# A two-layer graph network kernel: another order in the edge stage's turn, carried values of a softmax by one operation, and a last stage that works in pairs of tiles

## What was changed

Three stages are touched.

Edge stage. DVE's two parts of a turn (`first`, `second`) become one (`turn`), placed behind the subtraction for the next block; within it the emptying of item 0's and item 1's banks comes earlier, before the rest of d and before the split of item 2. ACT's turn begins with the split of item 0, takes item 2's squares of the turn before into the middle, and splits item 3 before the squares of items 0 and 1. The rounded and the rest parts of the scores are now 32 rows apart, so that DVE can add them (a new operation, 16x512 once a turn) before they are stored; ACT evacuates 16 rows instead of 32, and the stored scores have 16 rows.

Softmax stage. The additions of the two parts of the scores fall away, with two of the loads. The second scan of each of the four carried scans becomes one `scalar_tensor_tensor` with `upto`, the running product of the "same target" flags along the row; two new scans and two new ACT operations make it. The load of the edge weights into `s_edge` waits for the maximum instead of for the exponentials.

Last stage. Transposes, evacuation, product and residual work on two tiles at a time (512 columns of one bank); the bias product comes first and is 512 columns wide.

```diff
-                    def first(b, s, q):
+                    def scores_sum(b, s, q):
+                        dve.wait_ge(a_shi, b + 1)
+                        wait_reuse(dve, a_sout[s % 2], 32 * used_before(q, s))
+                        nc.vector.tensor_tensor(sc[:, s % 2, :], sc_hi[:, :], bank[3][32:VR, :], ALU.add).then_inc(a_ssb, 1)
+
+                    def turn(b, s, q):
+                        started = not (isinstance(b, int) and b == 0)
+                        s_prev, q_prev = (s - 1) % SL, q - (1 if s == 0 else 0)
                         node_low(b, 0)
-                        if not (isinstance(b, int) and b == 0):
-                            node_rows_out(b - 1, (s - 1) % SL, q - (1 if s == 0 else 0), 3)
+                        if started:
+                            node_rows_out(b - 1, s_prev, q_prev, 3)
+                            scores_sum(b - 1, s_prev, q_prev)
                         node_low(b, 1)
+                        node_rows_out(b, s, q, 0)
                         dve.wait_ge(a_dhi, b + 1)
                         nc.vector.tensor_tensor(d_lo[:, :, :], d_t[:, s % 2, :, :], d_hi[:, :, :].bitcast(FP32), ALU.subtract
                                                 ).then_inc(a_dlo, 1)
-                        node_rows_out(b, s, q, 0)
...
                                                 ).then_inc(a_hlo, 1)
+                        node_rows_out(b, s, q, 1)
+                        node_low(b, 2)
                         dve.wait_ge(a_xhi, b + 1)
...
                         last.then_inc(a_xlo, 1)
-                        node_low(b, 2)
-                        node_rows_out(b, s, q, 1)
-
-                    def second(b, s, q):
                         dve.wait_ge(a_wps, b + 1)
...
-                    pipeline(dve, EB, SL, SL, [(SL + 1, first), (SL, diff), (0, indices), (SL + 1, second)])
+                    pipeline(dve, EB, SL, SL, [(SL, diff), (0, indices), (SL + 1, turn)])
...
                     def turn(b, s, q):
+                        started = not (isinstance(b, int) and b == 0)
+                        s_prev, q_prev = (s - 1) % SL, q - (1 if s == 0 else 0)
+                        node_high(b, 0)
                         act.wait_ge(a_dps, b + 1)
...
                         last.then_inc(a_dsb, 1)
-                        node_high(b, 0)
+                        if started:
+                            scores_out(b - 1, s_prev, q_prev)
+                            square(b - 1, s_prev, 2)
+                        node_high(b, 1)
                         act.wait_ge(a_dsb, b + 1)
                         wait_reuse(act, a_sps, b)
                         nc.scalar.activation(d_hi[:, :, :], d_t[:, s % 2, :, :], ACT.Copy).then_inc(a_dhi, 1)
-                        if not (isinstance(b, int) and b == 0):
-                            scores_out(b - 1, (s - 1) % SL, q - (1 if s == 0 else 0))
-                        node_high(b, 1)
...
-                        if not (isinstance(b, int) and b == 0):
-                            square(b - 1, (s - 1) % SL, 3)
                         act.wait_ge(a_xps, b + 1)
...
                         node_high(b, 2)
+                        if started:
+                            square(b - 1, s_prev, 3)
+                        node_high(b, 3)
                         square(b, s, 0)
-                        node_high(b, 3)
                         square(b, s, 1)
-                        square(b, s, 2)
...
-                    def run_scan(to, keep, data, flag, op, back):
+                    def run_scan(to, keep, data, flag, op, back, upto):
...
-                        link(nc.vector.tensor_tensor_scan(v(to), v(keep), v(data), carry[0:RP, 0:1], op, op1))
+                        link(nc.vector.scalar_tensor_tensor(to[0:RP, :], upto[0:RP, :], carry[0:RP, 0:1], to[0:RP, :], op, op1))
...
+                    nc.vector.tensor_tensor_scan(upto_p[0:RP, :], same_p[0:RP, :], same_p[0:RP, :], 1.0, ALU.mult, ALU.mult
+                                                 ).then_inc(s_upto, 1)
+                    nc.vector.tensor_tensor_scan(upto_n[0:RP, ::-1], same_n[0:RP, ::-1], same_n[0:RP, ::-1], 1.0, ALU.mult, ALU.mult
+                                                 ).then_inc(s_upto, 1)
+                    dve.wait_ge(s_upto, 2)
...
-                    for score, rest in ((s_self, self_lo), (s_edge, edge_lo)):
-                        link(nc.vector.tensor_tensor(score[0:SP_ROWS, :], score[0:SP_ROWS, :], rest[0:SP_ROWS, :], ALU.add))
...
-                    hold(sp, s_exp, 2, sp_gate)
+                    hold(sp, s_maxed, 1, sp_gate)
...
+                    def transpose_pair(g, r, q):
+                        if r % 2 == 1:
+                            pe.wait_ge(e_mix, g + 1)
+                            wait_reuse(pe, e_rt_sb, PU * q + r // 2 - 1)
+                            for k in range(2):
+                                for a in range(A):
+                                    last = nc.tensor.transpose(bank[r // 2 % 2][:, k * D + a * P:k * D + (a + 1) * P],
+                                                               mix[:, (r - 1) % 4 + k, a * P:(a + 1) * P], ident[:, :])
+                            last.then_inc(e_rt, 1)
+
+                    def project_pair(g, r, q):
+                        if r % 2 == 1:
+                            pe.wait_ge(e_rt_sb, PU * q + r // 2 + 1)
+                            wait_reuse(pe, e_y, PU * q + r // 2 - 3)
+                            to = bank[2 + r // 2 % 4]
+                            nc.tensor.matmul(to[:, :], ones3[:, :], bc_parts[:, :, :].rearrange("p k d -> p (k d)"),
+                                             start=True, stop=False)
+                            for k in range(2):
+                                for a in range(A):
+                                    last = nc.tensor.matmul(to[:, k * D:(k + 1) * D], rt[:, (r - 1) % 8 + k, a, :], wc[:, a, :],
+                                                            start=False, stop=k == 1 and a == A - 1)
+                            last.then_inc(e_o, 1)
+                    pipeline(pe, NT, U, 2, [(0, transpose_pair), (2, project_pair)])
...
+                            nc.scalar.activation(of_pair(rt, r, 8), bank[r // 2 % 2][:, :], ACT.Copy).then_inc(e_rt_sb, 1)
...
+                            nc.vector.tensor_tensor(y[:, s, t:t + 2, :].rearrange("p t d -> p (t d)"),
+                                                    xin[:, s, t:t + 2, :].rearrange("p t d -> p (t d)"),
+                                                    bank[2 + r // 2 % 4][:, :], ALU.add).then_inc(e_y, 1)
```

More of the change, by code:

```diff
@@ L38 @@
 LAST_BASE = N - BLK
+VR = 32 + 2 * H
 MEAN, DINV, SQ, LAST = D, D + 1, D + 2, D + 3
@@ L129, in build @@
         out_bias = sb("out_bias", [P, D])
-        bc_parts = sb("bc_parts", [3, D], BF16)
+        bc_parts = sb("bc_parts", [3, 2, D], BF16)
         ones3 = sb("ones3", [3, P], BF16)
-        v_diff = sb("v_diff", [P, A, 4 * H], FP32R)
-        v_dst = sb("v_dst", [P, A, 4 * H], FP32R)
+        v_diff = sb("v_diff", [P, A, VR], FP32R)
+        v_dst = sb("v_dst", [P, A, VR], FP32R)
         w1_sb = sb("w1_sb", [3, P])
@@ L197, in build @@
         a_sps = sem("a_sps")
+        a_shi = sem("a_shi")
         a_ssb = sem("a_ssb")
@@ L210, in build @@
             vtmp = sb("vtmp", [P, A, H, 2], stack=ph)
-            v_diff32 = sb("v_diff32", [P, A, 2 * H], stack=ph)
-            v_dst32 = sb("v_dst32", [P, A, 2 * H], stack=ph)
+            v_diff32 = sb("v_diff32", [P, A, VR], stack=ph)
+            v_dst32 = sb("v_dst32", [P, A, VR], stack=ph)
             att_t = sb("att_t", [P, 2, H, A], stack=ph)
@@ L236, in build @@
             w1_rest = sb("w1_rest", [3, P], FP32R, stack=ph)
-            sc = sb("sc", [4 * H, 2, BLK], stack=ph)
-            pre = sb("pre", [2, 2, BLK], stack=ph)
+            sc_pre = sb("sc_pre", [34, 2, BLK], stack=ph)
+            sc = sc_pre[0:2 * H, :, :]
+            pre = sc_pre[32:34, :, :]
+            sc_hi = sb("sc_hi", [2 * H, BLK], stack=ph)
             xn = sb("xn", [P, 4, TB, D], stack=ph)
@@ L615, in turn @@
                         pe.wait_ge(s_v, 2)
-                        to = bank[3][0:4 * H, :]
+                        to = bank[3][0:VR, :]
                         for a in range(A):
@@ L658, in scores_out @@
                         act.wait_ge(a_sps, b + 1)
-                        wait_reuse(act, a_sout[s % 2], 32 * used_before(q, s))
-                        nc.scalar.activation(sc[:, s % 2, :], bank[3][0:4 * H, :], ACT.Copy).then_inc(a_ssb, 1)
+                        wait_reuse(act, a_ssb, b)
+                        nc.scalar.activation(sc_hi[:, :], bank[3][0:2 * H, :], ACT.Copy).then_inc(a_shi, 1)
                     def turn(b, s, q):
+                        started = not (isinstance(b, int) and b == 0)
+                        s_prev, q_prev = (s - 1) % SL, q - (1 if s == 0 else 0)
+                        node_high(b, 0)
```

(71 more changed lines are left out.)

22 lines of the change are left out of this document (11 added, 11 removed).

## What the kernel has to compute

```python
def gat(x, src, dst, ...):              # every node also has an edge to itself
    h = einsum('nf,hfd->hnd', x, W)
    e = leaky_relu(a_s[:, src] + a_d[:, dst], 0.2)
    # per head: softmax of e over the edges of one target
    agg = sum_h gw[h] * segment_sum(h[h][src] * alpha[:, None], dst)
    return layernorm(agg + gw @ bias_gat + x) @ Wo.T + bo

def gcn(h, src, dst, edge_attr, ...):
    w = sigmoid(silu(edge_attr @ W1 + b1) @ W2 + b2)
    norm = dinv[row] * w * dinv[col]     # dinv = rsqrt(segment_sum(w))
    return segment_sum((h @ Wc)[row] * norm[:, None], col) + bc

x = layernorm(x + gat(x, ...))
x = layernorm(x + gcn(x, ...))
```

## Baseline

| | |
|---|---|
| time, median of three | 3383.16 us (3382.11 to 3383.3) |
| the profiled execution | 3381.8 us, span 3380.0 us |
| busy over the span | PE 2937.1 us (87%), DVE 2566.0 us (76%), POOL 1991.4 us (59%), ACT 1833.7 us (54%) |
| edge stage, 100 to 600 us (37 turns) | PE 475.20 us busy, ACT 401.20, DVE 370.72, POOL 308.67; granted clock 1.00; DMA share 0.82 |
| last stage, 2900 to 3300 us (about 277 tiles) | PE 400.00 us busy, DVE 354.70, ACT 312.50, POOL 290.52; granted clock 1.00; DMA share 0.72 |
| softmax stage | DVE from 719.6 to about 830 us; its longest wait is 15.31 us for the loads at the start |
| chain that ended last | PE 17% of the span, nearly all of it in the last stage's products and transposes |

### One profiled run, no edit

The page is one execution under the profiler, slowest core; times in us unless marked ns, Lnnn a source line. Parts: engine busy times, 40 slices in busy tenths (PEclk is TensorE's granted clock), DMA queues, the critical chain, the costliest instruction groups (busy, mean ns, idle before and its releaser), DMA issues. The chain is left out here.

```text
span 3380.0 us, 71079 instructions
## 1 busy us (share of the span) xinstructions
PE 2937.1 (87%) x16764; PEld 2387.1 (71%) x16764; DVE 2566.0 (76%) x6397; ACT 1833.7 (54%) x4488; POOL 1991.4 (59%) x2092
## 2 busy tenths in 40 slices
PE   6999999942999999999999967888865558999998
PEld 5777777731888888888888856777754545666665
DVE  6777777767677777777777757999975557888887
ACT  4878887841232323323323325777765556777777
POOL 6666666512355555555555555666657767777774
PEclk8999999975999999999999988999987778999999
DMA  7888888740122222222222217999968886777775
GB/s 235 273 280 282 275 279 277 276 130 30 35 63 63 64 61 66 64 63 63 60 67 65 63 39 275 338 338 340 337 244 216 231 216 185 217 218 219 219 217 193
DMA packets 266303, 606.56 MB, mean 179 GB/s; under 512 B 41671, under 2 KB 137561, under 8 KB 266116
## 3 DMA queue, kind: packets, MB, share of 16 engines
q1 hardware_dynamic: 199950, 466.77, 40.0%
q0 software_dynamic: 65856, 139.12, 16.0%
q10 hardware_dynamic: 438, 0.00, 0.0%
HBM read 410.46 MB, written 238.09 MB: 192 GB/s over the span
## 5 line engine op out<-in xcount | busy, mean ns | idle before, releaser
L1151 DVE SCALAR_TENSOR_TENSOR acc<-bank,beta_cols_sb,acc 128x256 f32<-128x256 f32 x1176 | 506.3, 478 | 286.0 <-PE bank L1217 269.1
L1215 PE MATMUL bank<-w_hi,hi 128*128 128x512 f32 x1568 | 616.0, 393 | 12.0 <-POOL lo L1050 12.0
L1217 PE MATMUL bank<-w_hi,lo 128*128 128x512 f32 x1568 | 612.1, 390 | 0.0
L1216 PE MATMUL bank<-w_lo,hi 128*128 128x512 f32 x1568 | 611.9, 390 | 0.0
L1678 POOL DMA_INDIRECT gin_e<-gcn_tab,lidx_e x392 | 410.3, 1047 | 149.3 <-issue 145.3
L1100 ACT ACTIVATE acc<-bank,beta_cols_sb 128x256 f32<-128x256 f32 x392 | 164.5, 473 | 567.3 <-PE bank L1217 556.2
L1699 PE MATMUL bank<-wc,rt_e 128*128 128x256 f32 x1568 | 404.8, 381 | 0.0
L1215 PEld LDWEIGHTS bank<-w_hi,hi 128*128 128x128 f32 x1568 | 295.1, 188 | 71.8 <-issue 12.2
L1217 PEld LDWEIGHTS bank<-w_hi,lo 128*128 128x128 f32 x1568 | 294.9, 188 | 61.5
L1216 PEld LDWEIGHTS bank<-w_lo,hi 128*128 128x128 f32 x1568 | 295.2, 188 | 59.7
L1067 POOL TENSOR_TENSOR grow<-grow,trows 128x1028 f32<-128x1028 f32 x49 | 118.2, 2413 | 354.8 <-DVE grow L1174 307.3
(11 more groups left out here) (257 smaller groups left out, 7856.2 us busy)
## 6 DMA issues: line engine op xcount, KB each, us to landing
node_tab<-nrow SPq DMA_DIRECT2D x98, 520.0 KB, 3.6
rin<-node_tab SPq DMA_DIRECT2D x98, 520.0 KB, 6.5
x_tab<-xo SPq DMA_DIRECT2D x98, 520.0 KB, 4.9
xn<-in_x SPq DMA_DIRECT2D x98, 512.0 KB, 4.6
xin<-in_x SPq DMA_DIRECT2D x98, 512.0 KB, 7.1
x1in<-x_tab SPq DMA_DIRECT2D x98, 512.0 KB, 4.7
out_x<-xo_e SPq DMA_DIRECT2D x98, 512.0 KB, 2.7
gcn_tab<-trow SPq DMA_DIRECT2D x49, 520.0 KB, 4.6
```

The costliest lines, as they stand in the source:

```text
L1151: nc.vector.scalar_tensor_tensor(acc[:, t % 2, h, :], bank[n][:, h * D:(h + 1) * D], beta_cols_sb[:, 2 * n + h, bass.ds(u, 1)], acc[:, t % ...
L1215: nc.tensor.matmul(bank[n][:, :], hi[:, s, a, e], w_hi[:, a, w], start=a == 0, stop=False)
L1216: nc.tensor.matmul(bank[n][:, :], hi[:, s, a, e], w_lo[:, a, w], start=False, stop=False)
L1217: last = nc.tensor.matmul(bank[n][:, :], lo[:, s, a, e], w_hi[:, a, w], start=False, stop=a == A - 1)
```

## A guess before measuring

PE was taken to bound the edge and last stages, DVE the softmax stage. Gains of 20 + 14 + 32 = 66 us gave a forecast of 3317 us, range 3282 to 3354.

## Measured

Faster: a run takes 2.3% less time than it did.

The changed kernel takes 3302.53 us (median of four, 3301.75 to 3305.09), the kernel before 3382.64 us on the same chip; the ratio is 0.9768 (0.9755 to 0.978), so the change makes it 2.3% faster, 80 us. The forecast was 3317 us, 66 us faster.

What follows compares the result with a forecast made beforehand.

Steps and rivals of the forecast that it cites:

- Edge stage, forecast 20 us: Edge stage: DVE empties PE's banks earlier, two thirds of PE's wait go, 0.4 us a turn over 49 turns, 20 us.
- The addition of the score parts in VectorE's free time: Edge stage: one 512-column addition, about 0.6 us, comes onto DVE, which has 129 us free in 500.
- Softmax stage, forecast 14 us: Softmax chain on DVE: shorter scans 7.7 us, two additions gone 4 us, edge-weight wait about 2.5 us less; sum 14 us.
- Last stage, forecast 32 us at 0.08 us a tile: Last stage: loader idle before bias products occurs once per two tiles; up to 0.16, taken 0.08 us, over 392 tiles.
- The floor by GpSimd: Last stage: one gather a tile needs 1.01 + 0.30 us on GpSimd, so no tile below 1.31 us.
- The strongest way to the other side: Last-stage pairs wait for residuals, 31 us more; DVE lengthens edge turns, 15 us; ends 3415 us; slower by over 0.2%: 0.06.

## Looking back

### Why the forecast was right in direction and 14 us short

The kernel became 80 us faster (3382.64 to 3302.53 us), and the causes are three: VectorE empties the banks of TensorE's products earlier in the edge stage, TensorE changes half as often between kinds of products in the last stage, and VectorE's chain in the softmax stage is shorter. By stage, -20.5, -33.1 and -20.8 us; the three untouched stages between them were 4.8 us shorter in these two profiles.

- **Edge stage, forecast 20 us by a wait that shrinks to a third; measured 20.5.** The sum came out and its step didn't, so the agreement is luck. The forecast took two thirds of TensorE's recorded wait for the emptying of its banks, 22.5 us in 37 turns or 0.61 us a turn. By the spacing of its starts TensorE was held 1.36 us a turn, more than twice that, since a delay behind transposes is in part hidden in their recorded length. After the change it is held 0.94 us. The waits for the emptying no longer show at all, where two thirds were to go, but TensorE now waits 0.54 us a turn for the rest of item 2's split and 0.35 us for the hidden layer's rest, which were not in the sum. The rest of a turn is 12.2 us in both kernels. With ScalarE's old order kept, VectorE's new order alone took a turn from 13.59 to 13.01 us and the end of the edge stage from 724.4 to 694.5 us.
- **The addition of the score parts in VectorE's free time.** This step nearly held: with both engines' old orders the addition, 0.68 us a turn, and the new layout made a turn 0.04 us longer, some 2 us in all.
- **ScalarE's order as the cause.** It lets VectorE begin a turn earlier (its first wait is 1.35 us instead of 2.83), which looks like a gain; undone alone, it lost nothing: a turn took 13.01 us instead of 13.10, TensorE's wait for the hidden layer's rest was gone, and the kernel took 3298.8 us against 3302.5, a difference within the intervals. With VectorE's old order and ScalarE's new one the kernel took 3355.6 us, the edge stage longer than before the change. It is VectorE's order that the gain rests on.
- **Softmax stage, forecast 14 us; measured 20.8.** The four shorter operations (3.95 to 2.08 us, 7.5 us together), the two additions (4.3 us) and the wait for the edge weights (2.6 us) came as forecast. That a scan costs about twice an operation with the same elements agrees with the Trainium skill, "DVE: opcode table, instruction layouts, handler registers and perf-mode slots", section "6. Datapath and trigger behaviour", which says that the built-in scan runs at half throughput; 3.95 against 2.08 us is the number here. The step that failed is the wait at the stage's start: the forecast used the 15.31 us only as room for the two new scans and left its length alone, but two of the loads it waits for, of 784 KB each, were removed as well. With two such loads put back, the stage's first arithmetic came 5.9 us later and the stage took 6.0 us more (one execution). The term is 6.8 us, the largest part of the miss of 14; the next is the 4.8 us of the untouched stages.
- **Last stage, forecast 32 us at 0.08 us a tile; measured 33.1.** The reason given, one bias product instead of two for two tiles, is the right one. The columns are unchanged; a bias product of 256 columns held TensorE 0.209 us and one of 512 columns 0.315, the products by Wc of one tile 0.962 and those of two 1.837. With one bias product a tile again and everything else in pairs, a pair took 2.98 us instead of 2.71 and the kernel 3355.5 us. Up to 0.16 us a tile was named as the limit and 0.08 taken, as other engines were close; the pair of tiles saved 0.18 us, 0.09 a tile. No row gave that size, so its nearness is in part luck. The Trainium skill, "TensorE: Matmul & The Clock Gate", section "Step-by-step: what each phase is for", says that TensorE pulls weight loads ahead of running matmuls; the trace shows it within a run of products by Wc, and not at the changes: the loader sat idle 0.33 us before each bias product, and in pairs 0.17 us before the bias product and 0.23 before the first by Wc.
- **The floor by GpSimd was put at 1.31 us a tile, from one gather of 1.01 us and its pause of 0.30;** on the mean a gather takes 1.05 us, so the floor is 1.356 us, and it was reached: a tile took 1.356 us. In 400 us of the changed kernel no gather waited beyond its pause of 0.3 us. TensorE was busy throughout as well, but its shortest pair was 2.68 us against 2.71 on the mean, so the two are within 1.5% of each other. No run shortens the gathers, so which of them sets the pace now isn't shown; but as long as a gather takes this time, a tile can't take less than 1.356 us, whatever TensorE does.
- **The strongest way to the other side,** TensorE waiting for VectorE's residual in every pair, is half there. Waits of the changed kernel, 2850 to 3250 us:

```profile
DVE y_e L1803 <- PE bank L1738: 49.4, 147, 0.4
PEld bank L1725 <- DVE mix L1794: 20.9, 92, 0.3
```

VectorE waits for each pair's product, and TensorE's weight loader in 92 of 147 pairs for VectorE's mix. The matmul stream shows little of it: from the first product by Wc to the next transposes it took 1.83 or 1.84 us in pairs with and without that wait, 1.89 at the most, and the transposes behind the wait took 0.56 us instead of 0.53. With ScalarE's and VectorE's operations of the pair split in two, which lengthens VectorE's part by some 0.15 us, the stage took 4.9 us more, not 30; as the gathers too were 0.013 us longer there, the 4.9 us can't be put down to VectorE alone.

What stays open: the 4.8 us in untouched stages. About 4 of them lie in the fourth, whose residual additions on GpSimd span 456.7 us in the one profile of the kernel before and 452 to 454 in seven profiles of the changed kernel and its variants; with the scores' tensor at its old size it was 452.5.

### What to carry to other kernels

Where one engine bounds a stage, look at what it is held up by between its own instructions: the order in which another engine empties its banks, and its changes between kinds of products. Price these by the spacing of its starts, as recorded idle time was less than half of it here (0.61 of 1.36 us a turn), and ask which wait comes next when one goes. Take the price of another engine from the mean of many instructions and not from one (1.05 us a gather, not 1.01). Where operations are removed, look also for the transfers that go with them and at the wait they had ended.

### What the runs showed of the hardware that was not expected

- The cost of a change between kinds of products on TensorE is not one number: the same fp32 products of one tile, four records of 256 columns, took 0.96 us ahead of transposes or of a bias product that closed their sum, and 1.06 us ahead of a bf16 bias product that opened the next one in the same bank.
- A weight load that waits 0.2 to 0.3 us for its data costs far less than its length: with 92 such waits in 147 pairs the products by Wc kept their 1.83 to 1.84 us, and the transposes behind a wait took 0.56 us instead of 0.53.
- Reading `upto` as bf16 instead of f32 made the `scalar_tensor_tensor` no shorter: 2.08 us in both forms, on 126x1792.
